# Attention operands kept in SBUF and copied per head, transfers in another order, and a value bias as a product

## The diff under test

The two parts of q and k stay in SBUF, in tiles that live on through `attention`; the DRAM copy and its stores are gone. Per head, eight transfers from SBUF to SBUF fill the operands, and those of head 0 are issued inside `attention_operands`, per 512 columns, as soon as each part is made. Only head 1 is loaded ahead of the first row of maxima; head 2 follows behind the rows of the units 0 and 1. The first two experts' weights and the output weights are loaded in `attention_operands`, and ScalarE and GpSimd split the weights there. GpSimd fills the constant rows of one operand set ahead and of the two others inside `attention`, starting only after `norm_y` is done. The value bias is a product of a row of ones with the bias, added in PSUM, and ScalarE copies the values out. The output bias is added by GpSimd in the units 16 to 31, and the last gathers and stores are interleaved.

```diff
+        self.part = {n: sb("part_" + n, [P, PARTS, L], F32R) for n in "qk"}
...
+    def fill(self, pool, link, b):
+
+        for op in (self.q[b], self.k[b]):
+            for at in (ROWS, MAX_AT + ROWS):
+                link(pool.memset(op[at:at + TILE_ROWS - ROWS, :].bitcast(F32), 0.0))
+        link(pool.memset(self.k[b][ROWS:ROWS + PARTS, :].bitcast(F32), 1.0))
+        pool.nop().then_inc(self.filled, 1)
...
+    def load(self, sp, name, h, at, cols, loaded):
+
+        rows = slice(HD * h, HD * (h + 1))
+        for half in range(PARTS):
+            to = at + PARTS * HD * half
+            if name == "k":
+                sp.dma_start(self.k[h % G][to:to + PARTS * HD, cols].bitcast(F32),
+                             self.part["k"][rows, :, cols].bitcast(F32)).then_inc(loaded, 16)
+            else:
+                q = self.part["q"][rows, half:half + 1, cols].bitcast(F32)
+                sp.dma_start(self.q[h % G][to:to + PARTS * HD, cols].bitcast(F32),
+                             q.to_broadcast([HD, PARTS, cols.stop - cols.start])).then_inc(loaded, 16)
...
@@ attention_operands, SyncE
+            for e in range(2):
+                ew.load(sp, a, e, e, w_loaded[e])
+            for dst, src in ho.loads(a):
+                sp.dma_start(dst, src).then_inc(ho.loaded, 16)
             for m, (n, name) in enumerate(names):
                 sp.wait_ge(lo_ready, m + 1)
-                sp.dma_start(scr[name].rearrange("h e a t -> (h e) a t")[:, :, cols(n)], part[name][:, :, cols(n)].bitcast(F32))\
-                  .then_inc(stored, 16)
-            sp.wait_ge(stored, 16 * len(names))
+                for at in (MAX_AT, 0):
+                    so.load(sp, name, 0, at, cols(n), so.first_loaded[n])
...
@@ attention_operands, GpSimd
-            so.fill(pool, chain(pool, pool_chain), ident)
+            link = chain(pool, pool_chain)
+            pool.memset(one_row[:, :], 1.0).then_inc(one_ready, 1)
+            pool.wait_ge(one_ready, 1)
+            pool.wait_ge(norm_y.scales_ready, 1)
+            so.fill(pool, link, 0)
+            so.fill_values(pool, link)
+            link(pool.memset(so.neg_parts[:, :].bitcast(F32), 0.0))
+            for e in range(2):
+                pool.wait_ge(w_hi_ready, e + 1)
+                ew.pool_lo(pool, e)
...
@@ attention_operands, ScalarE
             norm_y.scalar_sqrt(act)
+            for e in range(2):
+                act.wait_ge(w_loaded[e], 32)
+                ew.scalar_hi(act, e).then_inc(w_hi_ready, 1)
             norm_12.scalar_sqrt(act)
...
+            for n in range(4):
+                act.wait_ge(v_mm, n + 1)
+                act.activation(vs[:, :, 4 * n:4 * n + 4, :].rearrange("p h i e -> p i h e"),
+                               bank("v", n).rearrange("p (i h e) -> p i h e", i=4, h=NH), ACT.Copy)
...
@@ attention_operands, TensorE, values
-                    ins = pe.matmul(bank("v", n)[:, P * i:P * i + P], h_T[:, t:t + P], w["v"][:, :],
-                                    start=True, stop=True)
-                ins.then_inc(pe_unit, 1)
+                    dst = bank("v", n)[:, P * i:P * i + P]
+                    pe.matmul(dst, h_T[:, t:t + P], w["v"][:, :], start=True, stop=False)
+                    ins = pe.matmul(dst, one_row[:, :], bias_v[:, :], start=False, stop=True)
+                ins.then_inc(v_mm, 1)
...
@@ attention, SyncE
-            for h in range(G):
-                for part in range(3):
-                    load(h, part)
-            for e in range(2):
-                ew.load(sp, a, e, e, w_loaded[e])
-            for dst, src in ho_loads:
-                sp.dma_start(dst, src).then_inc(ho_loaded, 16)
+            for name in "kq":
+                load(1, name)
             for u in range(N_UNIT):
                 neg_rows(u)
+                if u < 2:
+                    load(2, "kq"[u])
...
-                h, part = (u - CHUNK - 1) // CHUNK, (u - CHUNK - 1) % CHUNK
-                if h >= 0 and part < 3 and h + G < NH:
-                    if part == 0:
+                h, late = (u - CHUNK - 1) // CHUNK, (u - CHUNK - 1) % CHUNK
+                if h >= 0 and late < 2 and h + G < NH:
+                    if late == 0:
                         sp.wait_ge(score_ready, (h + 1) * NT * CHUNK)
-                    load(h + G, part)
+                    load(h + G, "kq"[late])
...
@@ attention, GpSimd
-                if u == 0:
+                if u < 2:
+                    pool.wait_ge(neg_ready, u + 1)
+                    so.fill(pool, link, u + 1)
+                    pool.wait_ge(so.filled, u + 2)
+                if u == 2:
                     for i in range(NT):
                         link(pool.tensor_scalar(x1[:, i, :], z[:, i, :], norm_y.shift[:, i:i + 1], None, ALU.add))
-                if u == 1:
+                if u == 3:
...
+                if NT <= u < 2 * NT:
+                    if u == NT:
+                        pool.wait_ge(ho.loaded, 32)
+                    link(pool.tensor_tensor(z[:, u - NT, :], z[:, u - NT, :], ho.bo[:, :], ALU.add))
...
@@ attention, ScalarE: the split of the experts' weights is gone from here
-            for e in range(2):
-                act.wait_ge(w_loaded[e], 32)
-                ew.scalar_hi(act, e).then_inc(w_hi_ready, 1)
```

More of the change, by code:

```diff
@@ L731, in __init__, with fill_values @@
         self.neg_parts = sb("neg_parts", [P, SQUARE], F32R)
-    def fill(self, pool, link, ident):
+        self.part = {n: sb("part_" + n, [P, PARTS, L], F32R) for n in "qk"}
+        self.first_loaded = [ctx.enter_context(nc.semaphore(f"so_first_loaded{c}")) for c in range(CHUNK)]
+        self.loaded = [ctx.enter_context(nc.semaphore(f"so_loaded{b}")) for b in range(G)]
+        self.filled = ctx.enter_context(nc.semaphore("so_filled"))
+    def fill(self, pool, link, b):
[4 more added lines that the diff above has]
+        pool.nop().then_inc(self.filled, 1)
+    def fill_values(self, pool, link):
         for b in range(G):
[L736 to L739, removed]
             link(pool.memset(self.v[b][:, :, :], 0.0))
             link(pool.memset(self.v[b][:, :, HD:2 * HD], 1.0))
-        link(pool.memset(self.neg_parts[:, :].bitcast(F32), 0.0))
+    def load(self, sp, name, h, at, cols, loaded):
[9 more added lines that the diff above has]
+                             q.to_broadcast([HD, PARTS, cols.stop - cols.start])).then_inc(loaded, 16)
 class Norm2:
@@ L771, in vector_scales, with attention_operands @@
         ins.then_inc(self.one.scales_ready, 1)
-def attention_operands(nc, a, x, y, norm_y, norm_12, vs, so, ident, scr):
+def attention_operands(nc, a, x, y, norm_y, norm_12, vs, so, ho, ew, ident):
     u = Units()
@@ L794, in attention_operands @@
         bias = {n: sb("bias_" + n, [P, 1]) for n in "qk"}
-        bias_v = sb("bias_v", [P, D])
+        bias_v = sb("bias_v", [1, D])
+        one_row = sb("one_row", [1, P])
         g1 = sb("g1", [P, 1])
         be1 = sb("be1", [P, 1])
-        part = {n: sb("part_" + n, [P, PARTS, L], F32R) for n in "qk"}
+        part = so.part
         loaded = sem("loaded")
@@ L808, in attention_operands @@
         lo_ready = sem("lo_ready")
-        stored = sem("parts_stored")
+        one_ready = sem("one_ready")
+        v_mm = sem("v_mm")
+        w_loaded = [sem(f"w_loaded{b}") for b in range(2)]
+        w_hi_ready = sem("w_hi_ready")
         col = lambda v: v.rearrange("(p o) -> p o", o=1)
@@ L813, in attention_operands @@
         loads += [(bias[n][:, :], col(a["b" + n])) for n in "qk"]
-        loads += [(bias_v[:, :], bcast_rows(a["bv"], P))]
+        loads += [(bias_v[:, :], bcast_rows(a["bv"], 1))]
         names = [(n, name) for n in range(CHUNK) for name in "qk"]
@@ L891, in _ @@
                                          op0=ALU.add, op1=ALU.subtract).then_inc(lo_ready, 1)
[L892 to L898, removed]
         @block.tensor
@@ L919, in _ @@
                 pe.wait_ge(lo_ready, n + 1)
+                if n == 0:
+                    pe.wait_ge(one_ready, 1)
                 for i in range(4):
                     t = P * (4 * n + i)
-                    ins = pe.matmul(bank("v", n)[:, P * i:P * i + P], h_T[:, t:t + P], w["v"][:, :],
-                                    start=True, stop=True)
-                ins.then_inc(pe_unit, 1)
+                    dst = bank("v", n)[:, P * i:P * i + P]
+                    pe.matmul(dst, h_T[:, t:t + P], w["v"][:, :], start=True, stop=False)
+                    ins = pe.matmul(dst, one_row[:, :], bias_v[:, :], start=False, stop=True)
+                ins.then_inc(v_mm, 1)
 PARTS = 2
@@ L953, in __init__, with loads, attention @@
         self.bo = sb("bo", [P, D])
-def attention(nc, a, x1, z, norm_y, norm_12, vs, so, ho, ew, scr):
+        self.loaded = ctx.enter_context(nc.semaphore("ho_loaded"))
+    def loads(self, a):
+        return [(self.wo[:, :], a["wo"]), (self.bo[:, :], bcast_rows(a["bo"], P))]
+def attention(nc, x1, z, norm_y, norm_12, vs, so, ho):
     with ExitStack() as ctx:
```

(37 more changed lines are left out.)

## What the kernel has to compute

```
x = x + layernorm(hyena(layernorm(x)))
y = layernorm(x)
h = layer_norm(y, g1, b1)
q = (h @ wq + bq) * 8 ** -0.5 ; k = h @ wk + bk ; v = h @ wv + bv     # 16 heads of 8
o = softmax(q @ k.T) @ v                                              # per head, 2048 x 2048 scores
y = y + o @ wo + bo
y = y + moe(layer_norm(y, g2, b2))                                    # 8 experts, top 2, 512 hidden
out = x + layernorm(y)
```

## The kernel as it stood

| what | value |
|---|---|
| measured, median of 3 | 1218.16 us (1216.93 to 1220.46) |
| profiled execution, its own time | 1218.69 us |
| its span in the profile | 1216.9 us |
| PE busy | 1060.8 us (87%) |
| DVE busy | 984.4 us (81%) |
| ACT busy | 832.8 us (68%) |
| POOL busy | 212.2 us (17%) |
| mean granted TensorE clock | 0.94 |

### Profiler output for the unedited kernel

One profiled execution on the slowest core, in us unless ns is written; L12 is line 12 of the kernel. 1 busy time (PEld: TensorE's weight loads), 2 busy tenths in 40 slices (PEclk: granted clock), 3 DMA queues, 4 the chain that ended last, 5 costly groups with the idle time before them and its releaser, 6 DMA issues. The chain is left out here.

```text
span 1216.9 us, 17999 instructions
## 1 busy us (share of the span) xinstructions
PE 1060.8 (87%) x6124; PEld 577.4 (47%) x6124; DVE 984.4 (81%) x1354; ACT 832.8 (68%) x1538; POOL 212.2 (17%) x465
## 2 busy tenths in 40 slices
PE   4879993454999999999999999999999758999994
PEld 2679792321333333333333333333333246877773
DVE  5876668554999999999999999999999366777777
ACT  4642521204888888888888888888888636888874
POOL 1300004514211111111111111111111226111100
PEclk9899997755999999999999999999999968999998
DMA  6131110421011111111111111111100110321001
GB/s 145 72 77 67 36 37 9 153 87 41 11 30 40 41 51 29 40 47 35 40 40 49 34 40 43 44 32 41 50 14 14 25 39 8 127 99 52 34 35 35
DMA packets 65839, 59.11 MB, mean 49 GB/s; under 512 B 48651, under 2 KB 58931, under 8 KB 62003
## 3 DMA queue, kind: packets, MB, share of 16 engines
q1 hardware_dynamic: 62496, 56.87, 15.9%
q10 hardware_dynamic: 3228, 1.18, 0.6%
q0 software_dynamic: 32, 0.00, 0.0%
HBM read 38.69 MB, written 5.31 MB: 36 GB/s over the span
## 5 line engine op out<-in xcount | busy, mean ns | idle before, releaser
L1189 DVE TENSOR_REDUCE at_maxes<-ps_m 128x1 f32<-128x1024 f32 x512 | 604.4, 1211 | 71.1 <-PE ps_m L1251 66.1
L1163 ACT ACTIVATE at_prob<-ps_s 128x512 f32<-128x512 f32 x1024 | 528.6, 604 | 106.3 <-PE ps_s L1239 106.3
L1251 PE MATMUL ps_m<-so_k,so_q 64*128 64x512 f32 x1024 | 417.5, 475 | 26.1 <-DMA so_q<-scr_q 24.7
L1239 PE MATMUL ps_s<-so_q,so_k 64*128 64x512 f32 x1024 | 375.9, 447 | 34.0 <-DMA so_q<-at_neg_T 15.4
L1239 PEld LDWEIGHTS ps_s<-so_q,so_k 64*128 64x128 f32 x1024 | 170.9, 186 | 334.4 <-ACT at_prob L1163 305.3
L1267 PE MATMUL ps_o<-at_prob,so_v 128*32 128x512 f32 x2048 | 273.7, 607 | 0.0
L1251 PEld LDWEIGHTS ps_m<-so_k,so_q 64*128 64x128 f32 x1024 | 172.9, 189 | 72.7 <-DVE at_maxes L1189 38.5
L1106 POOL TENSOR_TENSOR so_neg_parts<-at_neg,at_zeros 128x4 fp32r<-128x4 f32 x64 | 13.0, 203 | 580.9 <-DVE at_neg L1195 580.9
L1600 ACT ACTIVATE ex_hid<-ps_h,ex_b_e 128x512 f32<-128x512 f32 x128 | 90.7, 709 | 32.6 <-PE ps_h L1778 30.1
L1601 ACT ACTIVATE ex_hid_hi<-ps_h,ex_b_e 128x512 fp32r<-128x512 f32 x128 | 91.3, 713 | 0.0
L1562 DVE TENSOR_TENSOR ex_hid_lo<-ex_hid,ex_hid_hi 128x512 fp32r<-128x512 f32 x112 | 84.2, 794 | 0.0
(11 more groups left out here) (256 smaller groups left out, 1174.5 us busy)
## 6 DMA issues: line engine op xcount, KB each, us to landing
so_k<-scr_k SPq DMA_DIRECT2D x32, 256.0 KB
so_q<-scr_q SPq DMA_DIRECT2D x64, 128.0 KB
at_groups<-at_o_out SPq DMA_DIRECT2D x256, 32.0 KB, 2.0
ex_gate_b<-scr_gate SPq DMA_DIRECT2D x8, 1024.0 KB, 4.7
ew_w<-in_L_ffn_w_dram SPq DMA_DIRECT2D x16, 256.0 KB, 4.0
so_q<-at_neg_T SPq DMA_DIRECT2D x256, 1.0 KB
hy_m_fwd<-in_c_fwd_dram SPq DMA_DIRECT2D x1, 2112.0 KB, 8.4
hy_m_inv_i<-in_c_inv_dram SPq DMA_DIRECT2D x1, 2112.0 KB, 8.1
```

What stands on the lines that cost most here:

```text
L1163: act.activation(prob[n % 3][:, BANK * j:BANK * (j + 1)], score_bank(n * CHUNK + j), ACT.Exp)\
L1189: dve.tensor_reduce(maxes[:, t % NT, half:half + 1], ps_m[:, half, :], AX.X, ALU.max).then_inc(max_done, 1)
L1239: pe.matmul(score_bank(at), k_op[b][0:TILE_ROWS, P * k:P * (k + 1)], q_op[b][0:TILE_ROWS, BANK * c:BANK * (c + 1)], start=True, stop=True)\
L1251: ins = pe.matmul(ps_m[:, c // 2, BANK * (c % 2):BANK * (c % 2 + 1)], q_op[h % G][rows, P * i:P * (i + 1)], k_op[h % G][rows, BANK * c:BAN ...
```

## Measured

The edit cost 7.7% of the run time.

The changed kernel takes 1312.06 us (1310.59 to 1314.6) against 1217.55 us for the kernel before: 1.0775 times its time, with an interval of 1.0747 to 1.0802. It is slower by 94.5 us. The profiled execution has a span of 1311.5 us against 1216.9 us, and a mean granted TensorE clock of 0.914 against 0.940.

What follows compares the result with a forecast made beforehand. Where the change acts, transfers, not an engine, were taken to bound the kernel. Gains of 10 + 14.5 + 2 + 1 + 0.5 - 1 = 27 us gave 1191 us, range 1183 to 1200 us.

Steps and rivals of the forecast that it cites:

- the even stage of the attention keeps its 10.54 us a unit: Even stage: TensorE, VectorE and ScalarE pace each 10.54 us unit; SyncE's eight copies a head fit beside 2.59 us of rows.
- strongest way to the other side: Even stage: slow copies from eight partitions delay rows 1.5 us in 26 units, costing 39 us, giving 1230 us; slower 0.03.
- Start of the attention: Before the even stage: maxima start near 246.5 us, some 10 us earlier; scores follow sooner after them, 14.5 us more.
- the steps for the copies and the norm: Before the maxima: head 0's 32 small transfers take 21 us, maxima 10 us earlier; shorter VectorE operation and norm, 2 us.
- hide under SyncE's issuing: Start of the attention: value bias and ScalarE copies were claimed to be hidden while SyncE issues transfers.
- The first scores: Start of the attention: scores about 18.5 us after the maxima start instead of 33.0 us, a gain of 14.5 us.
- The VectorE operation that took 1.79 us beside GpSimd's fill: Before the maxima: this small operation should shrink, and perhaps the next norm too; 2 us together.
- The first score products: Start of the scores: a shorter idle stretch lets them run faster than 0.79 us, a gain of 1 us.
- GpSimd's crowding: Units 0 to 3: GpSimd's fills and adds crowd them, 1 us taken off the gain.
- The tail: End of the attention: a gain of perhaps half a microsecond.

## Afterwards

### Why the prediction was wrong

The forecast was 1191 us, 27 us less than before. Measured were 1312.06 us, 94.5 us more (1.0775 times, 1.0747 to 1.0802).

**The step that failed: that the even stage of the attention keeps its 10.54 us a unit.** The prediction argued that TensorE, VectorE and ScalarE pace the stage and that SyncE's eight copies a head, in two units, fit beside 2.59 us of row transfers. It gave these copies no price at all. An issue of some 0.7 us each, as on a queue that keeps up (the small copies of head 0 took 2.82 us for four, two large ones in a row 1.45 us), would have fitted. What was left out is how fast the copies drain. A copy for one head reads eight neighbouring partitions of SBUF, and such copies drained at 54 GB/s, where the loads of q from DRAM before ran in a window of 105 GB/s. Four of them, 512 KB, occupy the queue for about 10 us. The third and fourth hold SyncE in their issue (5.6 us for four instead of 2.8 us), and the four small row transfers of negated maxima that come next in the same queue take 5.87 us to issue instead of 2.66 us. TensorE cannot start a unit's scores without these rows; it waited for them 29 times, 96.5 us in all, 90.0 us of it in the 26 units with copies, and behind half of these waits its clock was at the lower level for a while, so that a product took up to 0.79 us instead of 0.49 us. A head took 51.1 us instead of 42.1 us, and from the first scores to the output projection 115.8 us were lost.

**The main cause, shown:** slow copies out of eight neighbouring partitions, issued four in a row ahead of the row transfers. Either half removed by itself brings the time back. With the copies reading every fourth partition (which gives a head rows of four heads) and nothing else changed the kernel took 1196.22 us; with the source in DRAM, 1201.82 us; with the slow copies kept but issued two per unit, 1202.48 us; without the copies from the fourth head on (which then works on old operands), 1201.55 us. The number of transfers, the added work of GpSimd, and the value products with their ScalarE copies are not what slows the even stage: the kernels with fast copies keep them all and run at 10.5 us a unit. What stretches an issue once copies pile up was not looked into; the runs show only that it follows the rate of the drain and the number of copies in a row.

**The mechanism was named, and judged wrongly.** The prediction gave as its strongest way to the other side that copies out of eight partitions drain slowly and hold up the rows, 1.5 us late in each of 26 units, 1230 us, and gave slower a chance of 0.03. The mechanism was the right one. The lateness was mis-sized: 9.0 us a head over two loaded units is 4.5 us a unit, three times as much, and so was the chance. The sum that was left out: the kernel before hides a burst of 512 KB at 105 GB/s, and its single load of k at 49 GB/s is only 256 KB; 512 KB at half the rate need some 10 us of a 10.5 us unit, and in SyncE's program rows (5.87 us), gathers (2.54 us) and a store (0.70 us) come on top of 5.6 us of copies, 14.7 us together.

**Start of the attention: right in direction, the first part too large.** The forecast had the maxima start at 246.5 us, and measured were 246.46 us, but that agreement is luck: this execution's stage began 2 us earlier. Counted from the first norm, 7.9 us were won (57.96 us to the first maxima before, 50.06 us after) where the steps for the copies and the norm promised 12 us. Two terms make up most of the missing 4 us. The 32 copies of head 0 took 23.1 us to issue (221.02 to 244.13 us, 0.72 us each) and not the 21 us of a price of 0.65 us each. And from the first norm to the first transfer 24.6 us passed instead of 25.3 us, so the norms gave 0.7 us where 2 us were promised. The value products did not hide under SyncE's issuing, as was claimed: the last ScalarE copy of the values ends at 245.87 us and the next block opens at 246.14 us, 2 us after the last copy of head 0 had been issued. As the forecast allowed these copies 2 us to land, no run shows whether this cost anything. The first scores were promised 18.5 us after the maxima. They came after 22.7 us, because the first rows stood behind the slow copies of head 1; with copies that read every fourth partition they came after 264.70 - 248.20 = 16.5 us, and that kernel is 5 us faster than the one without the copies from the fourth head on.

**Smaller terms.** The VectorE operation that took 1.79 us beside GpSimd's fill took 0.19 us. The first score products were no faster than before (0.79 us), against 1 us promised. What GpSimd's crowding cost in the first units, for which 1 us was taken off, was not measured by itself. The tail became longer, not shorter: TensorE waits 12.16 us for the next block instead of 10.11 us. The timelines of the kernel before (first) and of the changed one show why:

```profile
967.22 0.60 ACT L1170 ACTIVATE at_o_out<-ps_o 128x512 f32<-128x512 f32 x1 [1.19 <-PE ps_o L1267]
967.84 2.49 SPq L1059 DMA_DIRECT2D at_groups<-at_o_out  x4
...
977.26 3.12 PE L1394 MATMUL ao_ps<-ho_wo,ho_o_T 128*128 128x128 f32 x13 [10.11 <-PEq L962]
```

```profile
1060.70 0.60 ACT L1198 ACTIVATE at_o_out<-ps_o 128x512 f32<-128x512 f32 x1 [1.19 <-PE ps_o L1291]
...
1063.65 0.68 SPq L1088 DMA_DIRECT2D ho_o_T<-at_o_n  x1
1064.37 2.47 SPq L1082 DMA_DIRECT2D at_groups<-at_o_out  x4
...
1072.80 0.55 PE L1419 MATMUL ao_ps<-ho_wo,ho_o_T 128*128 128x128 f32 x1 [12.16 <-PEq L1004]
```

The last outputs are copied out by 1061.3 us, but their gather is issued at 1064.37 us, behind a store that waited for its own division; before, the gather followed at once. This is the changed order of the last gathers and stores, from which half a microsecond was hoped for; the wait is 2 us longer with it in every one of the four other kernels, too (12.13 to 12.17 us), but no run changes it alone. With the slow bursts of the even stage removed the change was worth 16.6 us (their copies left out) to 21.9 us (all copies fast), not 27 us.

### What to carry to other kernels

Price a transfer twice, by its issue and by its drain, and for the drain look at which partitions its source touches: a slice of eight neighbouring rows of an SBUF tile was slower to read here than the same bytes in DRAM (1312.06 us for the kernel against 1201.82 us). If a small transfer on the critical path shares a queue with large ones, the sum to make is how long the largest burst ahead of it takes to drain. A burst that does not fit can be spread over the units, which here cost nothing that shows. Or its rows can be laid out apart in SBUF, which made the copies fast; what it costs to produce them in that layout no run here shows.

### What the runs showed of the hardware

- While they drained, copies from eight neighbouring SBUF partitions ran at 54 to 63 GB/s; from eight partitions that lie four apart at 131 GB/s; from DRAM with the same shape at 141 GB/s. With the same 61202 packets and 52.62 MB on the queue, its packets took 283 us of the 16 DMA engines with neighbouring rows and 191 us with the rows apart.
- The issue of a 128 KB copy by SyncE took 0.72 us with two in a row and 1.40 us on average with four slow ones in a row, but 0.72 us with four fast ones: the issue stretches when slow copies pile up, also for the 1 KB transfers behind them (5.87 us for four instead of 2.66 us).
- Behind a wait of 4.59 us TensorE's granted clock was 0.75 over the unit and the products took 0.79 us; behind a wait of 3.20 us, a unit earlier, they took 0.49 us.
